# Second attention: heads in four 32-row groups, row maxima two banks per instruction

## The edit

The full attention gets a function of its own, `attend_full`. Head j of a group has its queries in rows 32j to 32j+23 of `q` and its keys in the same rows of `k_`, with the three parts one above the other; row 32j+24 holds the negated maxima (in `q`) and ones (in `k_`). A score product contracts 25 rows and a maximum product 24, each in the row group of its head. Two maximum products go to two neighbouring banks, and one VectorE instruction reduces both. The maxima of the next group but one begin in the last three steps of a group, and the turned maxima are placed by a DMA. There are three score banks instead of four, and two double banks for maxima in place of three single ones. The denominators of both halves are turned and inverted together. prepare_second stores queries and keys as three parts each (six stores per batch element instead of four).

```diff
-            "q2h": dram("q2h", (GROUPS, R, L)), "q2l": dram("q2l", (GROUPS, R, L)),
-            "k2h": dram("k2h", (GROUPS, R, L)), "k2l": dram("k2l", (GROUPS, R, L)),
+            "q2": dram("q2", (GROUPS, GH, 3 * HD2, L)), "k2": dram("k2", (GROUPS, GH, 3 * HD2, L)),
...
+def attend_full(nc, q_d, k_d, v_d, y_d, scale, t, c):
+    PAIRS = [(i, kk, p) for i in range(NT) for kk in range(NC) for p in (1, 0)]
...
+    EARLY = 3
+    AHEAD = 2 * EARLY
+    NB, NS, NP, NW = 3, 3, 4, 2
+    ROWS = 3 * HD2
+    AT_TURN, AT_DEN, AT_REC = NK - EARLY, 2, 5
...
+        if k < AT_TURN and first:
+            here += [("pair", 1, AHEAD + 2 * k), ("pair", 1, AHEAD + 2 * k + 1)]
+        if k >= AT_TURN and second:
+            here += [("pair", 2, 2 * (k - AT_TURN)), ("pair", 2, 2 * (k - AT_TURN) + 1)]
+        if k == AT_TURN and first:
+            here.append(("turn", 1, 0))
...
+            def place_max(g, buf):
+                hold(sp, rows_ready, g + 1, ones_set, NB, 0)
+                sp.dma_start(q[buf][ROWS:P:R, :].bitcast(F32),
+                             rows[:, :, :].bitcast(F32).rearrange("j c n -> j (c n)")).then_inc(max_in, 16)
...
+            def max_pair(w, bank, buf, n):
+                i, kk, p = PAIRS[n]
+                wait_from(pe, work_free, w - NW + 1)
+                for h in range(2):
+                    own = slice(R * (2 * p + h), R * (2 * p + h) + ROWS)
+                    last = pe.matmul(ps_w[:, bank, h, :], q[buf][own, i * P:(i + 1) * P],
+                                     k_[buf][own, kk * HALF:(kk + 1) * HALF], start=True, stop=True)
+                last.then_inc(work_full, 1)
...
+            def score(s, buf, k, j):
+                ch, kt = TILES[k]
+                slot = (buf * GH * NK + GH * k + j) % NS
+                own = slice(R * j, R * j + ROWS + 1)
+                wait_from(pe, exp_done, s * GH * NK + GH * k + j - NS + 1)
+                pe.matmul(ps_s[:, slot, :], k_[buf][own, kt * P:(kt + 1) * P],
+                          q[buf][own, ch * HALF:(ch + 1) * HALF], start=True, stop=True).then_inc(scores_ready, 1)
...
+                    score(s, buf, k, 0)
+                    score(s, buf, k, 1)
+                    for u in here[0:1]:
+                        unit(*u)
+                    score(s, buf, k, 2)
+                    score(s, buf, k, 3)
+                    for u in here[1:]:
+                        unit(*u)
+                    if k > 0:
+                        values(s, buf, rnd, k - 1)
...
+                dve.wait_ge(work_full, w + 1)
+                dve.reduce_max(part_max[:, i, 2 * p:2 * p + 2, kk], ps_w[:, bank, :, :], AX.X).then_inc(work_free, 1)
...
+            for i in range(NB):
+                dve.memset(k_[i][:, :].bitcast(F32), 1.0).then_inc(ones_set, 1)
...
-                for i, (dh, dl) in enumerate((("q2h", "q2l"), ("k2h", "k2l"))):
+                for i, (dst, parts) in enumerate((("q2", (hi, hi, lo)), ("k2", (hi, lo, hi)))):
```

More of the change, by code:

```diff
@@ L141, in build @@
         prepare_second(nc, t, s, c)
-        attend(nc, "f", False, s["q2h"], s["q2l"], s["k2h"], s["k2l"], s["v2"], s["y2"],
-               float(HD2) ** -0.5, t, c)
+        attend_full(nc, s["q2"], s["k2"], s["v2"], s["y2"], float(HD2) ** -0.5, t, c)
         experts(nc, t, s, c)
@@ L979, in _, with base, units, numbered @@
             divide(base + 1, (base + 1) % NW, s, s // NB, 1)
+def attend_full(nc, q_d, k_d, v_d, y_d, scale, t, c):
+    PAIRS = [(i, kk, p) for i in range(NT) for kk in range(NC) for p in (1, 0)]
+    NPAIR = len(PAIRS)
+    TILES = [(ch, kt) for ch in range(NC) for kt in range(NT)]
+    NK = len(TILES)
+    EARLY = 3
[3 more added lines that the diff above has]
+    AT_TURN, AT_DEN, AT_REC = NK - EARLY, 2, 5
+    PER = NPAIR + 4
+    HEAD = NPAIR + 1 + AHEAD
+    NLOAD = 2 * GH
+    assert NPAIR == 2 * NK and PER % NW == 0 and 4 * NK * NB % NS == 0
+    def base(s):
+        if isinstance(s, int) and s == 0:
+            return HEAD
+        if isinstance(s, int) and s == GROUPS:
+            return PER + PER * (GROUPS - 2) + (PER - AHEAD) + 3
+        if isinstance(s, int) and s == GROUPS - 1:
+            return PER + PER * (GROUPS - 2) + (PER - AHEAD)
+        return PER + PER * s
+    def units(s, k):
+        here = []
+        first, second = (not (isinstance(s, int) and s + n >= GROUPS) for n in (1, 2))
+        if k < AT_TURN and first:
[4 more added lines that the diff above has]
+            here.append(("turn", 1, 0))
+        if not (isinstance(s, int) and s == 0):
+            if k == AT_DEN:
+                here.append(("den", -1, 0))
+            if AT_REC <= k < AT_REC + NC:
+                here.append(("rec", -1, k - AT_REC))
+        return here
+    def numbered(s):
+        n, out = 0, []
+        for k in range(NK):
+            here = units(s, k)
+            out.append([(n + i, *u) for i, u in enumerate(here)])
+            n += len(here)
+        return out
+    with ExitStack() as ctx:
+        def sb(name, shape, dt=F32):
+            return ctx.enter_context(nc.sbuf_tensor(f"f_{name}", shape, dt))
+        def sem(name):
+            return ctx.enter_context(nc.semaphore(f"f_{name}"))
+        q = [sb(f"q{i}", [P, L], F32R) for i in range(NB)]
+        k_ = [sb(f"k{i}", [P, L], F32R) for i in range(NB)]
+        v = [sb(f"v{i}", [P, NT, GH * R]) for i in range(NB)]
+        probs = sb("probs", [P, NP, GH, HALF])
+        raw = sb("raw", [P, NC, HALF])
+        y = sb("y", [P, NC, HALF])
+        rec = sb("rec", [P, NT, GH])
+        wide = sb("wide", [P, NT, GH, R])
+        part_max = sb("part_max", [P, NT, GH, NC])
+        neg_max = sb("neg_max", [P, NT, GH])
+        rows = sb("rows", [GH, NC, HALF], F32R)
+        ps_w = ctx.enter_context(nc.psum_tensor("f_ps_w", [P, NW, 2, HALF], F32))
+        ps_s = ctx.enter_context(nc.psum_tensor("f_ps_s", [P, NS, HALF], F32))
+        ps_o = ctx.enter_context(nc.psum_tensor("f_ps_o", [P, HALF], F32))
+        ones_set = sem("ones_set")
+        operands_in = [sem(f"operands_in{i}") for i in range(NB)]
+        v_in = [sem(f"v_in{i}") for i in range(NB)]
+        work_full = sem("work_full")
+        work_free = sem("work_free")
+        neg_ready = sem("neg_ready")
+        rows_ready = sem("rows_ready")
+        max_in = sem("max_in")
+        scores_ready = sem("scores_ready")
+        exp_done = sem("exp_done")
+        pv_done = sem("pv_done")
+        raw_ready = sem("raw_ready")
+        rec_ready = sem("rec_ready")
+        wide_ready = sem("wide_ready")
+        y_ready = sem("y_ready")
+        y_out = [sem(f"y_out{i}") for i in range(NC)]
+        block = ctx.enter_context(nc.Block())
+        def run_steps(eng, step):
+            step(0, 0, 0)
+            step(1, 1, 0)
+            with eng.Fori(0, (GROUPS - 4) // NB) as it:
+                step(it * NB + 2, 2, it)
+                step(it * NB + 3, 0, it + 1)
+                step(it * NB + 4, 1, it + 1)
+            for s in range(GROUPS - 2, GROUPS):
+                step(s, s % NB, s // NB)
+        def ahead(buf, rnd, n):
+            return (buf + n) % NB, rnd + (buf + n) // NB
+        def exists(s):
+            return not (isinstance(s, int) and s >= GROUPS)
+        @block.sync
+        def _(sp):
+            def load(g, buf):
+                for j in range(GH):
+                    own = slice(R * j, R * j + ROWS)
+                    sp.dma_start(q[buf][own, :].bitcast(F32), q_d[g, j]).then_inc(operands_in[buf], 16)
+                    sp.dma_start(k_[buf][own, :].bitcast(F32), k_d[g, j]).then_inc(operands_in[buf], 16)
+            def load_v(g, buf):
+                sp.dma_start(v[buf][:, :, :], v_d[g].rearrange("p t j r -> p t (j r)")).then_inc(v_in[buf], 16)
+            def place_max(g, buf):
+                hold(sp, rows_ready, g + 1, ones_set, NB, 0)
+                sp.dma_start(q[buf][ROWS:P:R, :].bitcast(F32),
+                             rows[:, :, :].bitcast(F32).rearrange("j c n -> j (c n)")).then_inc(max_in, 16)
+            def store(s, ch):
+                hold(sp, y_ready, s * NC + ch + 1, ones_set, NB, 0)
+                sp.dma_start(y_d[s][:, ch * HALF:(ch + 1) * HALF], y[:, ch, :]).then_inc(y_out[ch], 16)
+            def step(s, buf, rnd):
+                if exists(s + 2):
+                    if not (isinstance(s, int) and s == 0):
+                        hold(sp, scores_ready, s * GH * NK, ones_set, NB, 0)
+                    load(s + 2, (buf + 2) % NB)
+                    if not (isinstance(s, int) and s == 0):
+                        hold(sp, pv_done, s * NK, ones_set, NB, 0)
+                    load_v(s + 2, (buf + 2) % NB)
+                if not (isinstance(s, int) and s == 0):
+                    for ch in range(NC):
+                        store(s - 1, ch)
+                if exists(s + 1):
+                    place_max(s + 1, (buf + 1) % NB)
+            sp.wait_ge(ones_set, NB)
+            load(0, 0)
+            load(1, 1)
+            load_v(0, 0)
```

(186 more changed lines are left out.)

## The program it belongs to

```python
x = x + layernorm(latent_attention(layernorm(x)))
x = x + layernorm(ffn(layernorm(x)))
# in ffn, the part touched: B, S, H, HD = 4, 1024, 16, 8
q, k = rope(x @ Wq + bq), rope(x @ Wk + bk); v = x @ Wv + bv
scores = einsum('bhqd,bhkd->bhqk', q, k) / sqrt(HD)
ao = einsum('bhqk,bhkd->bhqd', softmax(scores), v)
# then ao @ Wo + bo, layernorm, top-2 gating, experts, layernorm
```

## Baseline

| | |
|---|---|
| time, median of 3 | 2500.67 us (2498.91 to 2503.34) |
| profiled execution, span | 2500.3 us (the page lists no other time for this execution) |
| mean granted TensorE clock | 0.924 |
| busy: TensorE, VectorE, ScalarE, GpSimd | 2251.1, 1644.8, 1248.9, 597.7 us |
| maxima of the full attention, VectorE | 1024 instructions, 633.5 us |
| exponentials of the full attention, ScalarE | 1024 instructions, 535.6 us |

### Its profile

The page is one execution under the profiler, slowest core; times in us unless marked ns, Lnnn a source line. Parts: engine busy times, 40 slices in busy tenths (PEclk is TensorE's granted clock), DMA queues, the critical chain, the costliest instruction groups (busy, mean ns, idle before and its releaser), DMA issues. The chain is left out here.

```text
span 2500.3 us, 44151 instructions
## 1 busy us (share of the span) xinstructions
PE 2251.1 (90%) x13136; PEld 1398.2 (56%) x13136; DVE 1644.8 (66%) x3593; ACT 1248.9 (50%) x2333; POOL 597.7 (24%) x616
## 2 busy tenths in 40 slices
PE   5659999989999975659999999999999879999998
PEld 3235555555555535425555555555555369998997
DVE  3468886877868835768777777777777223444443
ACT  2215554544545540125666566666666635555554
POOL 0006775866767770110000000000000000000000
PEclk8759998999989977758999999999999979999999
DMA  6751131131113004740111101011100120011100
GB/s 184 243 135 43 48 78 45 48 81 45 48 50 77 14 19 174 285 131 5 42 39 35 31 31 35 31 49 34 35 31 10 39 90 22 31 35 35 31 9 14
DMA packets 66698, 153.92 MB, mean 62 GB/s; under 512 B 8508, under 2 KB 26052, under 8 KB 65924
## 3 DMA queue, kind: packets, MB, share of 16 engines
q1 hardware_dynamic: 66440, 150.75, 20.4%
HBM read 87.54 MB, written 62.91 MB: 60 GB/s over the span
## 5 line engine op out<-in xcount | busy, mean ns | idle before, releaser
L893 DVE TENSOR_REDUCE f_part_max<-f_ps_w 128x1 f32<-128x512 f32 x1024 | 633.5, 682 | 165.0 <-PE f_ps_w L693 165.0
L872 ACT ACTIVATE f_probs<-f_ps_s 128x512 f32<-128x512 f32 x1024 | 535.6, 603 | 311.9 <-PE f_ps_s L746 309.1
L872 ACT ACTIVATE a_probs<-a_ps_s 128x512 f32<-128x512 f32 (+3 forms) x768 | 352.7, 491 | 393.2 <-PE a_ps_s L748 247.2
L893 DVE TENSOR_REDUCE a_part_max<-a_ps_w 128x1 f32<-128x512 f32 (+3 forms) x768 | 386.4, 549 | 131.2 <-PE a_ps_w L695 104.3
L693 PE MATMUL f_ps_w<-f_many,f_one 96*128 96x512 f32 x1024 | 425.2, 433 | 26.5 <-DMA f_many<-k2h 26.5
L746 PE MATMUL f_ps_s<-f_one,f_many 100*128 100x512 f32 x1024 | 423.9, 426 | 5.6 <-issue 4.8
L593 POOL TENSOR_TENSOR a_sums<-a_sums,a_probs 128x512 f32<-128x512 f32 (+3 forms) x384 | 375.5, 1009 | 29.7 <-ACT a_probs L872 29.0
L746 PEld LDWEIGHTS f_ps_s<-f_one,f_many 100*128 100x128 f32 x1024 | 191.5, 191 | 251.1 <-ACT f_probs L872 138.4
L746 PE MATMUL a_ps_s<-a_many,a_one 97*128 97x512 f32 (+3 forms) x768 | 312.4, 427 | 17.1 <-issue 11.4
L693 PE MATMUL a_ps_w<-a_one,a_many 96*128 96x512 f32 (+3 forms) x768 | 297.8, 427 | 31.1 <-DMA a_one<-k1h 20.8
L766 PE MATMUL f_ps_o<-f_probs,f_v 128*32 128x512 f32 x2048 | 273.6, 606 | 0.5 <-ACT f_probs L872 0.5
(11 more groups left out here) (184 smaller groups left out, 2264.5 us busy)
## 6 DMA issues: line engine op xcount, KB each, us to landing
a_many<-q1h SPq DMA_DIRECT2D x32, 512.0 KB, 6.7
q1h<-q_hi SPq DMA_DIRECT2D x16, 512.0 KB, 2.7
q1l<-q_lo SPq DMA_DIRECT2D x16, 512.0 KB, 4.0
a_many<-q1l SPq DMA_DIRECT2D x16, 512.0 KB, 8.6
y<-a_y SPq DMA_DIRECT2D x32, 256.0 KB, 2.0
m_y<-y SPq DMA_DIRECT2D x4, 2048.0 KB, 8.0
v<-m_v_ext SPq DMA_DIRECT2D x4, 2048.0 KB, 8.2
f_v<-v SPq DMA_DIRECT2D x16, 512.0 KB, 3.4
```

What stands on the lines that cost most here:

```text
L872: nc.scalar.activation(probs[:, k % NP, j, lo:HALF], ps_s[:, (GH * k + j) % NS, lo:HALF], ACT.Exp, scale=scale).then_inc(exp_done, 1)
L893: dve.reduce_max(part_max[:, i, j, kk:kk + 1], ps_w[:, bank, 0:width], AX.X).then_inc(work_free, 1)
```

## Timing with the edit

Run time went up by 7.3%.

The changed kernel took 2679.62 us (median of 4, 2667.9 to 2697.39) against 2502.01 us: slower by 178 us, where 2340 us had been predicted. The ratio taken over the runs is 1.073 (95% interval 1.068 to 1.078). The profiled execution took 2690.38 us, its span is 2688.6 us, and its mean granted clock 0.786 instead of 0.924.

A forecast was written before the change was run, and what follows sets the result against it. TensorE bounds the second attention, then VectorE: fifteen groups at 42.6 us (639) plus a last of 35 make 674 us against 849, a gain of 175; about 20 given back, stores and fill small, hence 2340 us, range 2295 to 2415.

The forecast's parts named there:

- The gain from the row groups: Second attention: a key step's eight score and maximum products overlap in four row groups, 0.6 to 0.9 us instead of 2.0.
- The clock term: Second attention: about 20 us given back, as the lighter TensorE stream may at times fall to the half clock.
- The reason given for the clock: Opening maxima: one product per 0.68 us left the clock at 0.50; the lighter stream may fall there at times.
- The outcome feared: Second attention: row groups overlap but the clock stays at half throughout, about 56 us a group, 2545 us; chance of slower 0.05.
- VectorE did not become the limit: Second attention: VectorE was to take over, two two-bank maxima taking 2.32 us a step, above ScalarE's 2.07 and TensorE's 1.9.
- the extra stores: Stores of queries and keys before the second attention: claimed to cost 2 to 3 us more.
- The shorter fill: Fill of the second attention, before its first score: claimed to return a few us.

## Review

### Why the prediction was wrong

The prediction was 2340 us, a gain of 160; measured were 2680 us against 2502, a loss of 178. The main cause: score and maximum products that contract 25 and 24 rows, each within a group of 32 rows, instead of 100 and 96 did not keep TensorE's clock at its full level. In the full attention the granted clock fell to 0.64 on average, where every window of 100 us from 1200 to 1900 us had stood at 0.97 or more, and a key step takes 4.15 us at the half clock against 2.69 at the full one (3.08 before). With the products spread over all rows again, and the rest of the loop kept, the clock was 0.98 to 1.00, the step 3.08 us and the kernel 2535 us: 144 of the 178 us come from the row groups.

- **The gain from the row groups at the full clock was of the right kind.** The prediction had the eight products of a step overlap. Four of them do, starting within 0.01 us of one another, and a step is 0.39 us shorter than before. At that clock this would be a faster kernel, by an estimate from single steps: 256 steps at 2.69 us are 689 us, against 788 at 3.08.
- **The clock term was mis-sized, and this is the step that failed.** About 20 us were given back, mainly for it, on the grounds that the clock had stood at 0.50 in the opening maxima and that the new stream would be lighter only at times. With 28% of the time at the full clock, 100 us hold 28/2.69 + 72/4.15 = 27.8 steps, so 256 steps take some 920 us; against 689 the clock costs about 230 us (an estimate from these rows), more than ten times what was set aside. Less the 99 us of the point above, some 130 us are lost, near the 144 that spreading the products over all rows gave back.
- **The reason given for the clock was not the one at work.** The prediction took the cause for a stream thinned in time, and had in its favour that the opening maxima of the kernel before, ahead of its first score, stood at 0.50 with one product of 96 rows per 0.60 us (weight loads at 1110.38 and 1110.98 us; it read 0.68). But the clock falls without thinning. With all heads' products in one row group (heads 1 to 3 using head 0's data), nothing overlaps and TensorE is 100% busy in a window of 100 us, and that window stands at 0.50; the kernel took 3037 us. The stream with 121 rows has the same step at the full clock (3.08 and 3.07 us) and stays at 0.98 to 1.00. Most of those 121 rows multiply zeros, so rows fed with zeros were enough. The changed kernel's thinner stream, at 0.56 to 0.74, stood no lower than the dense one in one row group, at 0.50 to 0.64. And each time the clock came back in these two kernels, 28 and 22 times, TensorE had begun, at most 3.3 us before, one of the products of 128 rows that turn a tile in four of the 16 steps. The Trainium skill, "TensorE: Matmul & The Clock Gate", section "What's actually happening", says that the clock gate goes by how busy the engine has been; the 0.50 at 100% busy shows that the profile's busy share is not what decides here.
- **The outcome feared was named, with too little weight.** The sentence on the slow side (row groups overlap, the clock stays at half throughout) came to 2545 us with 56 us per group. The measured step at half clock, 4.15 us, makes 66 us in 16 steps alone: the products and waits around the value products' 1.93 us took 2.2 us, where 1.2 or more had been put.
- **At the full clock, VectorE did not become the limit.** Its two reductions took 2.42 us, about as forecast (2.32), but the step was 2.69: the fourth score waits 0.44 us for a bank of the three, and holds up the second pair and the value products behind it. Moved ahead of that score, the value products gave a step of 2.60 us. Sixteen steps of 2.69 us are 43 us, where 37 and 2.5 of waits had been put; that is some 50 us over fifteen groups at the full clock.
- **The stage began later than forecast, and the stores are at most a part of it.** The full attention's first instruction came at 1092.5 us instead of 1081.6, where 2 to 3 us had been put for the extra stores. Of these 11 us, 4 were there when prepare_second made its first addition (970.8 us instead of 966.7), and that start moves from one execution to the next (959.7 to 970.8 in the six kernels with the new stores). The preparation itself took 7 to 8 us longer in all six (121.7 to 122.7 us from that addition to the full attention, 114.9 before); that the stores alone make this was not tested. The shorter fill returned nothing: 56 us instead of 55 from the first instruction to the first score.

Adding products is a check from the other side: two 128-row products per step, whose results are thrown away, brought the clock to 0.89 to 0.99 in most windows and made the changed kernel 78 us faster (2601 us). They also fill the stream, so that run alone doesn't tell rows from density. Not settled: whether the number of rows counts or the group of 32 rows as such, since every product of 24 or 25 rows here lay in one; why only some of the turns brought the clock up; and why, with all rows, the stage is 18 us longer than before (867 us against 849), which with the 16 us later start of its scores makes the part of the 178 us (about 33) that remains. That the heads 1 to 3 used copies of head 0's data in the run with one row group was not tested apart.

### What to carry to other kernels

Before packing small products into row groups, read the granted clock of a stretch where products of few rows already run alone, and price the packed loop at both clock levels; a TensorE that is 100% busy in the profile may still be at half speed. Padding the contraction with zero rows left the step of the serial products as it was (3.08 us against 3.07) and kept the full clock, which here was worth more than the overlap. Where the clock moves within one loop, look at what the engine ran just ahead of each rise. And once the bound moves, walk the new loop's chain through its buffers: three banks for four scores put a wait into every step.

### What was not expected of the hardware

- With the same instructions and order, 25 and 24 rows in one row group gave a granted clock of 0.50 to 0.64 per 100 us in the full attention, 121 and 120 rows 0.98 to 1.00, both with TensorE busy 95% or more of the time.
- In two traces of loops with 24- and 25-row products the clock rose 50 times in all, each time at most 3.3 us behind the start of a product that turns a tile (128 rows); such times were 18% and 25% of the stretch.
- Work whose result is thrown away made a kernel faster: 2601 us against 2680.
- Alternating two 121-row scores with a pair of 24-row maxima in separate row groups made a step of 3.18 us, longer than eight serial products of full height (3.08).
